# Transposing the first normalisation's tiles by DMA on SyncE's queue instead of by TensorE and VectorE

## The chip, the cores and the metric

The kernel runs on the 8 cores of one Trainium2 chip. Every core runs the same program on its own slice of the tokens and exchanges nothing with the others. The metric is device time in microseconds of the slowest core. Engines are named as the profile names them: PE is TensorE, DVE VectorE, ACT ScalarE, POOL GpSimd, SP SyncE; SP does nothing here but issue DMAs.

## The reference

One layer of a post-norm transformer on x of shape (4, 2048, 2048), in float32:

```python
x = layernorm(x + attention(x, w_qkv, b_qkv, w_out, b_out))   # 16 heads of 128, causal
x = layernorm(x + ffn(x, gate, up, down))                     # I = 8192, weights 8 bit
# ffn: (silu(h @ Wg.T) * (h @ Wu.T)) @ Wd.T, W = (w - 128) * scale per output row
# layernorm: (x - mean) / sqrt(var + 1e-5), no gain, no bias
```

Two cores share one of the four sequences. Each computes the output of 1024 tokens (8 tiles of 128) and, for attention, the keys and values of all 2048.

## The kernel before

The program is written engine by engine: each of the five engines has one block with its instructions in order, and semaphores tie them together. There is no scheduler; the order in the code is the order on the engine. It runs through these stages:

1. Projections of q, k, v and attention, head by head (to about 830 us of the span).
2. Output projection and first normalisation, by tile t of 128 tokens. TensorE multiplies the heads' outputs by the output weights (L813, 64 matmuls per tile, in two halves; three pairs of PSUM banks go round). GpSimd adds the bias to the residual tile `xt` that SP has loaded from `xq` (L306). VectorE adds the product (L551), takes statistics (L557, L559), ScalarE the root (L418), VectorE normalises in place (L563). GpSimd stores the normalised tile to `xn` for later (L309), ScalarE casts it to bf16 in `xnb` (L422), of which there are two buffers.
3. `transpose_xn(t)` on TensorE (L799): the bf16 tile of 128 tokens by 2048 features is transposed in 16 blocks of 128x128 into two PSUM banks `PX`, and `copy_xt(t)` on VectorE copies them (L528, two copies of 128x1024) into `XNT`, which holds the features on the partitions and all 1024 tokens along them. TensorE does the transposes of tile t-1 after the projection of tile t. VectorE does the copies of t-1 between the additions and the statistics of tile t.
4. Gate and up matmuls (L825) over `XNT`, 64 blocks `ic` of 128 inner features, each for both halves `th` of 512 tokens; after each eight blocks the down matmuls (L870, L884). For `ic == 0` the order is special: gate and up of the first token half, then the transposes of tile 7, then gate and up of the second half.
5. Second normalisation and output.

Around stage 2, SP's queue holds, in this order: the loads of the eight residual tiles (`xq`, three buffers), the loads of the first two blocks of down weights (`stg`), then gate/up and down weights block by block (`stg4`, `stg`). GpSimd's queue holds, between its additions, the stores of the normalised tiles. The buffers of `xt`, `xnb` and the later `HB` lie in one arena, `AWa`; `XNT` lies in the arena `AZa`.

Of the kernel before, what the change touches and what calls it, by code (L numbers as in the profile page):

```python
# [9 lines left out]
BF16 = mybir.dt.bfloat16  # L10
# [11 lines left out]
NQT = 8  # L22
# [40 lines left out]
def build_nc():  # L63
    nc = bass.Bass("TRN2", target_bir_lowering=False)
# [18 lines left out]
    with ExitStack() as es:  # L83
        ent = es.enter_context
# [12 lines left out]
        ident = ent(nc.sbuf_tensor("ident", [128, 128], BF16))  # L97
# [17 lines left out]
        ps = [ent(nc.psum_tensor(f"ps{i}", [128, 512], F32)) for i in range(8)]  # L115
        PTa = ps[3][:].bitcast(BF16)
        PTb = ps[4][:].bitcast(BF16)
        PX = [ps[6][:].bitcast(BF16), ps[7][:].bitcast(BF16)]


        c_dma = ent(nc.semaphore("c_dma"))
# [4 lines left out]
        wo_dma = [ent(nc.semaphore(f"wo_dma{i}")) for i in range(8)]  # L126
        xq_dma = [ent(nc.semaphore(f"xq_dma{i}")) for i in range(3)]
        xs_dma = [ent(nc.semaphore(f"xs_dma{i}")) for i in range(3)]
        xr_dma = [ent(nc.semaphore(f"xr_dma{i}")) for i in range(2)]
        gu_dma = [ent(nc.semaphore(f"gu_dma{i}")) for i in range(2)]  # L130
        wd_dma = [ent(nc.semaphore(f"wd_dma{i}")) for i in range(2)]
# [8 lines left out]
        pb_tr = ent(nc.semaphore("pb_tr"))  # L140
        av_mm = ent(nc.semaphore("av_mm"))
        op_mm = ent(nc.semaphore("op_mm"))
        tr_mm = ent(nc.semaphore("tr_mm"))
        g_mm = ent(nc.semaphore("g_mm"))
        u_mm = ent(nc.semaphore("u_mm"))
        dn_mm = ent(nc.semaphore("dn_mm"))
# [5 lines left out]
        xb_ok = ent(nc.semaphore("xb_ok"))  # L152
# [16 lines left out]
        mv_ok = ent(nc.semaphore("mv_ok"))  # L169
        rstd_ok = ent(nc.semaphore("rstd_ok"))  # L170
        xn_ok = ent(nc.semaphore("xn_ok"))
        xt_cp = ent(nc.semaphore("xt_cp"))
        u_cast = ent(nc.semaphore("u_cast"))
        h_ok = ent(nc.semaphore("h_ok"))
        acc_ok = ent(nc.semaphore("acc_ok"))
# [24 lines left out]
        XNT = reg(AZa, 0, 16384, BF16)  # L200
# [6 lines left out]
        xnb = [reg(AWa, 24576 + 4096 * i, 2048, BF16) for i in range(2)]  # L207
# [7 lines left out]
        @block.sync  # L215
        def _(e):
            for dst, src in ((bqkv_s, bqkv_d), (gsc_s, gsc_d), (usc_s, usc_d),
                             (mask_s, mask_d), (ident, ident_d)):
                e.dma_start(dst[:], src.ap()).then_inc(c_dma, 16)
            e.dma_start(wide[:], bass.AP(bout_d, 0, [[0, 128], [1, D]])).then_inc(wide_dma, 16)  # L220

            def load_gu(ic):
                if ic >= 2:
                    e.wait_ge(g_cast, ic - 1)
                    e.wait_ge(u_cast, ic - 1)
                e.dma_start(stg4[ic % 2][:], wgu_d.ap()[ic]).then_inc(gu_dma[ic % 2], 16)

            def load_wd(ic):
                if ic >= 2:
                    e.wait_ge(wd_cast, ic - 1)  # L230
                e.dma_start(stg[ic % 2][:], wd_d.ap()[ic]).then_inc(wd_dma[ic % 2], 16)

            load_gu(0)
            load_gu(1)
            for t in range(NQT):
                if t < 2:
                    e.wait_ge(pn_ok, NH * NQT)
                elif t == 2:
                    e.wait_ge(pa_tr, NH * NQT)
                    e.wait_ge(pb_tr, NH * NQT // 2)  # L240
                else:
                    e.wait_ge(xs_dma[t % 3], 16 * (t // 3))
                    e.wait_ge(xb_ok, t - 2)
                e.dma_start(xt[t % 3], xq_d.ap()[t]).then_inc(xq_dma[t % 3], 16)
            load_wd(0)
            load_wd(1)
            for ic in range(NIC):
                k = ic % 8
                if ic + 2 < NIC:
                    load_gu(ic + 2)  # L250
                if k < 4:
                    for n in (8 * (ic // 8) + 2 * k + 2, 8 * (ic // 8) + 2 * k + 3):
                        if n < NIC:
                            load_wd(n)
            e.wait_ge(yl_ok, 1)
            e.dma_start(y_d.ap()[NQT - 1, :, 1024:2048], YB[3][:, 1024:2048]).then_inc(yl_dma, 16)
            e.wait_ge(yl_dma, 16)
# [74 lines left out]
        def _(e):  # L332
# [83 lines left out]
            for t in range(NQT):  # L416
                e.wait_ge(mv_ok, t + 1)
                e.activation(std[:], mv[:, 1:2], AF.Sqrt, bias=c_eps[:]).then_inc(std_ok, 1)  # L418
                e.wait_ge(xn_ok, t + 1)
                if t >= 2:  # L420
                    e.wait_ge(tr_mm, 2 * (t - 1))
                e.activation(xnb[t % 2], xt[t % 3], AF.Identity).then_inc(xb_ok, 1)  # L422

            for ic in range(NIC):
# [34 lines left out]
        def _(e):  # L459
# [62 lines left out]
                        e.tensor_scalar_add(Oattn[:, h * 1024 + (j // 4) * 512: h * 1024 + (j // 4) * 512 + 512],  # L522
                                            ps[5][:], bqkv_s[:, 32 + h:33 + h]).then_inc(o_cp, 1)

            def copy_xt(t):
                for k in range(2):
                    e.wait_ge(tr_mm, 2 * t + k + 1)
                    e.tensor_copy(  # L528
                        XNT[:, k * 8192:(k + 1) * 8192].rearrange("p (c s) -> p c s", c=8)[:, :, t * 128:(t + 1) * 128],
                        PX[k].rearrange("p (c s) -> p c s", c=8)).then_inc(xt_cp, 1)  # L530

            def up_cast(ic):
                e.wait_ge(gu_dma[ic % 2], 16 * (ic // 2 + 1))
                if ic >= 2:
# [8 lines left out]
            for t in range(NQT):  # L543
                x = xt[t % 3]
                e.wait_ge(bias_ok, t + 1)
                for half in range(2):
                    m = 2 * t + half
                    e.wait_ge(op_mm, m + 1)
                    for b in range(2):
                        lo = half * 1024 + b * 512  # L550
                        e.tensor_tensor(x[:, lo:lo + 512], ps[2 * (m % 3) + b][:], x[:, lo:lo + 512],  # L551
                                        OP.add).then_inc(rs_ok, 1)
                if t:
                    copy_xt(t - 1)
                for b in range(4):
                    e.wait_ge(rs_ok, 4 * t + b + 1)
                    e.bn_stats(bst[:, 6 * b:6 * b + 6], x[:, b * 512:(b + 1) * 512]).then_inc(bn_ok, 1)  # L557
                e.wait_ge(bn_ok, 4 * t + 4)
                e.bn_aggr(mv[:], bst[:]).then_inc(mv_ok, 1)  # L559
                e.wait_ge(std_ok, t + 1)  # L560
                e.reciprocal(rstd[:], std[:]).then_inc(rstd_ok, 1)
                e.wait_ge(rstd_ok, t + 1)
                e.tensor_scalar(x, x, mv[:, 0:1], rstd[:], OP.subtract, OP.mult).then_inc(xn_ok, 1)  # L563
            copy_xt(NQT - 1)

            for ic in range(NIC):
                k = ic % 8
                e8 = ic // 8
                if ic == 0:
                    e.wait_ge(xs_dma[2], 32)  # L570
                    e.wait_ge(tr_mm, 2 * NQT)
                for th in range(2):
                    if th == 0:
                        e.wait_ge(u_mm, ic + 1)
# [85 lines left out]
        def _(e):  # L660
# [66 lines left out]
            for h in range(NH):  # L727
                vg = h // 2 + 1
                v0 = 4 * (h % 2)
                for j in range(NQT):  # L730
# [7 lines left out]
                    for kt in range(nkt):  # L738
                        tgt = PTa if kt < 8 else PTb
                        t = e.transpose(tgt[:, (kt % 8) * 128:(kt % 8) * 128 + 128],  # L740
                                        Pb2[n % 2][:, kt * 128:(kt + 1) * 128], ident[:])
# [48 lines left out]
            e.wait_ge(s_cp, S_PER_HEAD * NH)  # L790
            e.wait_ge(pj_ev, PROJ_GROUPS)

            def transpose_xn(t):
                e.wait_ge(xb_ok, t + 1)
                for k in range(2):
                    if t:
                        e.wait_ge(xt_cp, 2 * (t - 1) + k + 1)
                    for c in range(8):
                        r = e.transpose(PX[k][:, c * 128:(c + 1) * 128],  # L799
                                        xnb[t % 2][:, (k * 8 + c) * 128:(k * 8 + c + 1) * 128], ident[:])  # L800
                        if c == 7:
                            r.then_inc(tr_mm, 1)

            for t in range(NQT):
                for half in range(2):
                    m = 2 * t + half
                    if m >= 3:
                        e.wait_ge(rs_ok, 2 * (m - 3) + 2)
                    for ac in range(NH):
                        if m == 0 and ac % 2 == 0:  # L810
                            e.wait_ge(wo_dma[ac // 2], 16)
                        for b in range(2):
                            r = e.matmul(ps[2 * (m % 3) + b][:],  # L813
                                         Oattn[:, ac * 1024 + t * 128: ac * 1024 + t * 128 + 128],
                                         WoT[:, ac * 2048 + half * 1024 + b * 512: ac * 2048 + half * 1024 + b * 512 + 512],
                                         start=(ac == 0), stop=(ac == NH - 1))
                            if ac == NH - 1 and b == 1:
                                r.then_inc(op_mm, 1)
                if t:
                    transpose_xn(t - 1)  # L820

            def proj_gu(ic, w, bank, ths, sem):
                for dc in range(NDC):
# [7 lines left out]
            for ic in range(NIC):  # L831
# [4 lines left out]
                e.wait_ge(g_cast, ic + 1)  # L836
                if ic == 0:
                    e.wait_ge(rs_ok, 4 * NQT)
                    e.wait_ge(xt_cp, 2 * (NQT - 1))
                    e.wait_ge(u_cast, 1)  # L840
                    proj_gu(0, 0, 0, [0], None)
                    proj_gu(0, 1, 2, [0], None)
                    transpose_xn(NQT - 1)
                    e.wait_ge(xt_cp, 2 * NQT)
                    proj_gu(0, 0, 0, [1], g_mm)
                    proj_gu(0, 1, 2, [1], u_mm)
                    continue
# [106 lines left out]
```

## Time and profile before

| | |
|---|---|
| median of three runs | 2313.28 us (2312.98, 2313.28, 2492.36) |
| the profiled execution | 2311.25 us |
| its span on the slowest core (core 0) | 2309.7 us |
| spans of the eight cores | 2298.9 to 2309.7 us |
| mean granted clock of TensorE | 0.984 to 0.987 |
| busy: PE, weight loads, DVE, ACT, POOL | 95%, 51%, 38%, 30%, 4% of the span |

All rows are of core 0. Stage 2 runs from 831 us to the seam with stage 4 at about 970 us. Times in timelines, windows and the chain are microseconds from the start of the span.

### The profile page before, as it was taken

The page shows a single profiled execution, that of the slowest core. Times are in us where ns is not written, and L with a number is a line of the kernel's source. Part 1 is how long each engine was busy: PE and PEld are TensorE (multiplying, and loading weights), DVE is VectorE, ACT ScalarE, POOL GpSimd, SP SyncE. Part 2 cuts the span into 40 slices and gives each one's busy share as a digit, 9 for nine tenths or more (in the row PEclk, how much of TensorE's full clock was granted, in tenths as well). Part 3 has the DMA queues.
Part 4 walks back from the last instruction along what each step waited for, and adds up shares of the span by engine and source line. Part 5 has one row for each costly group of instructions (what it writes and reads, how often), then busy time and mean ns, then how long its engine had stood idle before and what let it go on. Part 6 is the DMA issues. An engine that isn't in the chain of part 4 may idle for free.

```text
span 2309.7 us, 33359 instructions; the slowest of 8 cores (2298.9 to 2309.7 us)
## 1 busy us (share of the span) xinstructions
PE 2198.4 (95%) x12808; PEld 1178.8 (51%) x13024; DVE 872.9 (38%) x1851; ACT 682.6 (30%) x788; POOL 89.2 (4%) x101
## 2 busy tenths in 40 slices
PE   2899999999999879999999999999999999999996
PEld 1566766676667534444444444444444444444442
DVE  0155555555555645412213213223214123123556
ACT  0243434343443421241231230320330420511415
POOL 2000000000000123100000000000000000000000
PEclk9999999999999889999999999999999999999998
DMA  9613122222121464420020120110110110200413
GB/s 168 94 20 56 20 38 38 38 38 38 19 50 26 62 151 146 157 87 19 19 73 19 37 64 10 38 63 10 55 55 1 60 51 1 83 28 1 146 37 146
DMA packets 40730, 130.47 MB, mean 56 GB/s; under 512 B 4224, under 2 KB 12416, under 8 KB 35328
## 3 DMA queue, kind: packets, MB, share of 16 engines
q0 software_dynamic: 19984, 67.64, 14.0%
q1 hardware_dynamic: 20592, 60.69, 8.1%
q8 instruction: 108, 1.77, 0.3%
q14 instruction: 46, 0.38, 0.1%
HBM read 153.48 MB, written 16.78 MB: 74 GB/s over the span
## 4 chain that ended last, share of the span: by engine, by line
PE 94%; DMA 2%; issue 1%; DVE 1%; POOL 0%; another core or an unknown queue 0%; ACT 0%; DVEq 0%; POOLq 0%; ACTq 0%
PE ps L825 38%; PE ps L884 16%; PE ps L672 10%; PE ps L698 9%; PE ps L813 5%; PE ps L686 5%; PE ps L740 3%; PE ps L782 3%; PE ps L715 2%; PE ps L870 2%; DMA AXa<-xkv 2%; DMA wst<-wqk 0%; DVE AWa L498 0%; PE ps L799 0%
## 5 line engine op out<-in xcount | busy, mean ns | idle before, releaser
L825 PE MATMUL ps<-AZa,wst 128*128 128x512 bf16 x4014 | 881.1, 379 | 7.5 <-DVE AZa L528 3.3
L825 PEld LDWEIGHTS ps<-AZa,wst 128*128 128x128 bf16 x4096 | 400.6, 98 | 486.2 <-issue 3.3
L884 PE MATMUL ps<-AZa,AWa 128*128 128x512 bf16 x1755 | 386.0, 379 | 1.9
L430 ACT ACTIVATE gsb<-ps,gsc_s 128x512 f32<-128x512 f32 x128 | 80.9, 683 | 933.7 <-PE ps L825 933.7
L576 DVE SCALAR_TENSOR_TENSOR AWa<-ps,usc_s,gsb 128x512 bf16<-128x512 f32 x128 | 90.2, 747 | 699.8 <-PE ps L825 699.8
L884 PEld LDWEIGHTS ps<-AZa,AWa 128*128 128x128 bf16 x1792 | 175.3, 98 | 211.5
L672 PE MATMUL ps<-AXa,wst 128*128 128x512 bf16 x1006 | 235.2, 385 | 47.3 <-DMA AXa<-xkv 41.2
L698 PE MATMUL ps<-wst,AXa 128*128 128x256 bf16 x2048 | 233.4, 273 | 0.9 <-DMA wst<-wv 0.2
L698 PEld LDWEIGHTS ps<-wst,AXa 128*128 128x128 bf16 x2048 | 200.3, 98 | 30.1 <-issue 0.6
L601 DVE TENSOR_TENSOR AXa<-ps,AXa 128x512 f32<-128x512 f32 x192 | 130.5, 690 | 189.5 <-PE ps L884 167.2
L672 PEld LDWEIGHTS ps<-AXa,wst 128*128 128x128 bf16 x1024 | 101.2, 99 | 167.6 <-issue 54.0
L355 ACT ACTIVATE AWa<-AWa,negm 128x256 f32<-128x256 f32 (+7 forms) x128 | 159.5, 1246 | 19.0 <-DVE negm L486 19.0
L511 DVE COPY AWa<-ps 128x1024 bf16<-128x1024 bf16 (+3 forms) x128 | 75.4, 589 | 203.5 <-PE ps L740 203.5
L402 ACT ACTIVATE wst<-stg,c 128x2048 bf16<-128x2048 uint8 x64 | 127.9, 2000 | 0.7 <-DMA stg<-wgu 0.7
L411 ACT ACTIVATE AZa<-stg,c 128x2048 bf16<-128x2048 uint8 x64 | 124.3, 1994 | 0.0
L474 DVE TENSOR_SCALAR_CACHE_REDUCE AWa<-ps 128x512 f32<-128x512 f32 x192 | 124.1, 684 | 0.4 <-PE ps L715 0.3
L813 PE MATMUL ps<-AXa,AZa 128*128 128x512 bf16 x500 | 113.6, 386 | 9.4 <-DMA AXa<-wout 7.3
L478 DVE CUSTOM_DVE_ANT_0 AWa<-ps,mask_s 128x256 f32<-128x256 f32 (+1 forms) x128 | 71.0, 555 | 134.1 <-PE ps L715 133.9
L686 PE MATMUL ps<-AXa,wst 128*128 128x512 bf16 (+1 forms) x544 | 116.1, 367 | 0.0
L498 DVE TENSOR_SCALAR AWa<-AWa,rvec 128x256 bf16<-128x256 f32 (+7 forms) x128 | 105.0, 820 | 0.4
L337 ACT ACTIVATE AZa<-ps,bqkv_s 128x512 bf16<-128x512 f32 x64 | 44.0, 687 | 203.2 <-PE ps L672 203.2
L740 PE MATMUL ps<-ident,AWa 128*128 128x128 bf16 x1152 | 88.0, 223 | 16.2 <-DVE AWa L498 16.1
(74 smaller groups left out, 1163.6 us busy)
## 6 DMA issues: line engine op xcount, KB each, us to landing
stg<-wgu SPq DMA_DIRECT2D x64, 512.0 KB, 3.6
wst<-wqk POOLq DMA_DIRECT2D x32, 512.0 KB, 6.1
stg<-wd SPq DMA_DIRECT2D x64, 256.0 KB, 2.6
AXa<-xkv POOLq DMA_DIRECT2D x16, 512.0 KB, 47.2
wst<-wv POOLq DMA_DIRECT2D x8, 1024.0 KB, 8.1
AXa<-wout POOLq DMA_DIRECT2D x8, 1024.0 KB, 31.0
AWa<-xq SPq DMA_DIRECT2D x8, 1024.0 KB, 5.5
xn<-AWa POOLq DMA_DIRECT2D x8, 1024.0 KB, 4.2
```

Source lines behind the costliest of these rows:

```text
L355: e.activation(S32[s][:, 0:L], S32[s][:, 0:L], AF.Exp, bias=negm[:, s:s + 1], accum_out=sums[:, s:s + 1]).then_inc(ex_ok, 1)
L402: e.activation(wbf[2 * (ic % 2)], stg4[ic % 2][:, 0:2048], AF.Identity, bias=c128[:]).then_inc(g_cast, 1)
L411: e.activation(WD[:, (ic % 8) * 2048:(ic % 8 + 1) * 2048], stg[ic % 2][:], AF.Identity, bias=c128[:]).then_inc(wd_cast, 1)
L474: e.tensor_scalar(dst, ps[(c - 1) % 3][:, 0:nn], 0.0, -3.0e38, OP.add, OP.max, accum_out=mx4[:, 4 * s + kc:4 * s + kc + 1]).then_inc(s_cp, 1)
L601: e.tensor_tensor(acc, ps[4 * (t % 2) + b][:], acc, OP.add).then_inc(acc_ok, 1)
L672: m = e.matmul(ps[6 + n % 2][:], WK[:, dc * 128:(dc + 1) * 128], Xbkv[:, dc * 2048 + c * 512: dc * 2048 + c * 512 + 512], start=(dc == 0), ...
L686: m = e.matmul(ps[6 + n % 2][:, 0:(b - a) * 128], WQ[:, dc * 128:(dc + 1) * 128], own, start=(dc == 0), stop=(dc == NDC - 1))
L698: m = e.matmul(ps[6 + n % 2][:, t * 256:(t + 1) * 256], Xbkv[:, dc * 2048 + (2 * c + t) * 128: dc * 2048 + (2 * c + t) * 128 + 128], WV[:, ...
L740: t = e.transpose(tgt[:, (kt % 8) * 128:(kt % 8) * 128 + 128], Pb2[n % 2][:, kt * 128:(kt + 1) * 128], ident[:])
L813: r = e.matmul(ps[2 * (m % 3) + b][:], Oattn[:, ac * 1024 + t * 128: ac * 1024 + t * 128 + 128], WoT[:, ac * 2048 + half * 1024 + b * 512: ...
L825: r = e.matmul(ps[bank + th][:], wbf[w][:, dc * 128:(dc + 1) * 128], XNT[:, dc * 1024 + th * 512: dc * 1024 + th * 512 + 512], start=(dc = ...
L884: r = e.matmul(ps[bank][:], HB[:, kk * 1024 + t * 128: kk * 1024 + t * 128 + 128], WD[:, kk * 2048 + b * 512: kk * 2048 + b * 512 + 512], ...
```

## The change

TensorE's `transpose_xn`, VectorE's `copy_xt`, the two PSUM tiles `PX` and the semaphores `tr_mm` and `xt_cp` go. In their place SP issues one transposing DMA for each tile, from `xnb` straight to the tile's columns of `XNT`, once ScalarE's cast is done. These stand on SP's queue between the loads of the residual tiles: three loads ahead, then by turns transpose t and load t+3, then the last transposes, then the weight loads. Two semaphores `xt_dma`, one for each buffer of `xnb`, count them. ScalarE's cast of tile t waits for the DMA of tile t-2. Gate and up of the first token half wait for the DMAs of tiles 0 to 3, of the second half for all eight.

```diff
-        PX = [ps[6][:].bitcast(BF16), ps[7][:].bitcast(BF16)]
...
+        xt_dma = [ent(nc.semaphore(f"xt_dma{i}")) for i in range(2)]
...
             load_gu(0)
             load_gu(1)
-            for t in range(NQT):
+            def load_xq(t):
                 if t < 2:
                     e.wait_ge(pn_ok, NH * NQT)
...
                     e.wait_ge(xs_dma[t % 3], 16 * (t // 3))
                     e.wait_ge(xb_ok, t - 2)
                 e.dma_start(xt[t % 3], xq_d.ap()[t]).then_inc(xq_dma[t % 3], 16)
+            for t in range(3):
+                load_xq(t)
+            for t in range(NQT):
+                e.wait_ge(xb_ok, t + 1)
+                e.dma_start(XNT.rearrange("p (c s) -> p c s", c=16)[:, :, t * 128:(t + 1) * 128],
+                            xnb[t % 2], transpose=True).then_inc(xt_dma[t % 2], 16)
+                if t + 3 < NQT:
+                    load_xq(t + 3)
             load_wd(0)
             load_wd(1)
...
                 e.wait_ge(xn_ok, t + 1)
                 if t >= 2:
-                    e.wait_ge(tr_mm, 2 * (t - 1))
+                    e.wait_ge(xt_dma[t % 2], 16 * (t // 2))
                 e.activation(xnb[t % 2], xt[t % 3], AF.Identity).then_inc(xb_ok, 1)
...
-                if t:
-                    copy_xt(t - 1)
...
-            copy_xt(NQT - 1)
...
                 if ic == 0:
                     e.wait_ge(xs_dma[2], 32)
-                    e.wait_ge(tr_mm, 2 * NQT)
+                    for i in range(2):
+                        e.wait_ge(xt_dma[i], 64)
...
-                if t:
-                    transpose_xn(t - 1)
...
                     e.wait_ge(rs_ok, 4 * NQT)
-                    e.wait_ge(xt_cp, 2 * (NQT - 1))
+                    for i in range(2):
+                        e.wait_ge(xt_dma[i], 32)
                     e.wait_ge(u_cast, 1)
                     proj_gu(0, 0, 0, [0], None)
                     proj_gu(0, 1, 2, [0], None)
-                    transpose_xn(NQT - 1)
-                    e.wait_ge(xt_cp, 2 * NQT)
+                    for i in range(2):
+                        e.wait_ge(xt_dma[i], 64)
                     proj_gu(0, 0, 0, [1], g_mm)
                     proj_gu(0, 1, 2, [1], u_mm)
```

On TensorE the seam between the last projection (L813), the transposes (L799) and gate and up (L825) reads before:

```order
L813 MATMUL ps<-AXa,AZa 128x512 [waits rs_ok]
L813 MATMUL ps<-AXa,AZa 128x512 x31
L799 MATMUL ps<-ident,AWa 128x128 [waits xb_ok,xt_cp]
L799 MATMUL ps<-ident,AWa 128x128 x7
L799 MATMUL ps<-ident,AWa 128x128 [waits xt_cp]
L799 MATMUL ps<-ident,AWa 128x128 x7
L825 MATMUL ps<-AZa,wst 128x512 [waits g_cast,rs_ok,xt_cp,u_cast]
L825 MATMUL ps<-AZa,wst 128x512 x31
L799 MATMUL ps<-ident,AWa 128x128 [waits xb_ok,xt_cp]
L799 MATMUL ps<-ident,AWa 128x128 x7
L825 MATMUL ps<-AZa,wst 128x512 [waits xt_cp]
L825 MATMUL ps<-AZa,wst 128x512 x31
```

and now, where L799 is the projection and L809 gate and up:

```order
L799 MATMUL ps<-AXa,AZa 128x512 [waits rs_ok]
L799 MATMUL ps<-AXa,AZa 128x512 x31
L809 MATMUL ps<-AZa,wst 128x512 [waits g_cast,rs_ok,xt_dma0,xt_dma1,u_cast]
L809 MATMUL ps<-AZa,wst 128x512 x31
L809 MATMUL ps<-AZa,wst 128x512 [waits xt_dma0,xt_dma1]
L809 MATMUL ps<-AZa,wst 128x512 x31
```

The transposes are gone, those between the projections of earlier tiles too, and gate and up wait for the DMAs instead of the copies.

On SP's queue the loads of residual tiles 2 to 7 and the first weight loads read before:

```order
L244 DMA AWa<-xq 128x2048 [waits pa_tr,pb_tr]
L244 DMA AWa<-xq 128x2048 [waits xs_dma0,xb_ok]
L244 DMA AWa<-xq 128x2048 [waits xs_dma1,xb_ok]
L244 DMA AWa<-xq 128x2048 [waits xs_dma2,xb_ok]
L244 DMA AWa<-xq 128x2048 [waits xs_dma0,xb_ok]
L244 DMA AWa<-xq 128x2048 [waits xs_dma1,xb_ok]
L231 DMA stg<-wd 128x2048 x2
L226 DMA stg<-wgu 128x4096 [waits g_cast,u_cast]
```

and now:

```order
L242 DMA AWa<-xq 128x2048 [waits pa_tr,pb_tr]
L247 DMA_TRANSPOSE AZa<-AWa 128x16x128 [waits xb_ok]
L242 DMA AWa<-xq 128x2048 [waits xs_dma0,xb_ok]
L247 DMA_TRANSPOSE AZa<-AWa 128x16x128 [waits xb_ok]
L242 DMA AWa<-xq 128x2048 [waits xs_dma1,xb_ok]
...
L247 DMA_TRANSPOSE AZa<-AWa 128x16x128 [waits xb_ok] x3
L229 DMA stg<-wd 128x2048 x2
L226 DMA stg<-wgu 128x4096 [waits g_cast,u_cast]
```

Each load of a residual tile from the fourth on has a transposing DMA ahead of it, and the weight loads have three.

## Rows read from the trace of the kernel before

**Rows 1.** The page, section 4: the chain that ended last, by engine and line.

```profile
PE 94%; DMA 2%; issue 1%; DVE 1%; POOL 0%; another core or an unknown queue 0%; ACT 0%; DVEq 0%; POOLq 0%; ACTq 0%
PE ps L825 38%; PE ps L884 16%; PE ps L672 10%; PE ps L698 9%; PE ps L813 5%; PE ps L686 5%; PE ps L740 3%; PE ps L782 3%; PE ps L715 2%; PE ps L870 2%; DMA AXa<-xkv 2%; DMA wst<-wqk 0%; DVE AWa L498 0%; PE ps L799 0%
```

**Rows 2.** Busy time by stretch: a middle tile and most of the stage.

```profile
core 0: us, PE busy (x) PEld busy (x) DVE busy (x) ACT busy (x) POOL busy (x), PEclk, DMA share, GB/s
873.00:887.00 14.00, 13.95 (x77) 6.81 (x77) 7.22 (x12) 2.21 (x2) 5.11 (x2) 1.00 0.42 152
857.00:951.00 94.00, 93.48 (x498) 45.51 (x507) 51.76 (x86) 15.29 (x15) 30.72 (x13) 1.00 0.37 135
```

**Rows 3.** The chain in order of time: start us, length us, what.

```profile
928.04 0.89 PE ps L799 x16
...
942.75 0.89 PE ps L799 x16
...
948.01 9.46 PE ps L813 x43
```

**Rows 4.** The timeline: start, length, engine, line, operation, [idle before <- releaser].

```profile
863.02 1.91 ACT L422 ACTIVATE AWa<-AWa 128x2048 bf16<-128x2048 f32 x1 [1.81 <-DVE AWa L563]
...
957.29 1.06 PE L799 MATMUL ps<-ident,AWa 128*128 128x128 bf16 x16
957.56 1.29 DVE L551 TENSOR_TENSOR AWa<-ps,AWa 128x512 f32<-128x512 f32 x2 [5.62 <-PE ps L813]
958.76 1.28 DVE L528 COPY AZa<-ps 128x1024 bf16<-128x1024 bf16 x2
959.96 2.46 DVE L557 BATCH_NORM_STATS2 bst<-AWa 128x6 f32<-128x512 f32 x4
...
960.51 6.85 PE L825 MATMUL ps<-AZa,wst 128*128 128x512 bf16 x31 [2.17 <-DVE AZa L528]
...
965.05 1.91 ACT L422 ACTIVATE AWa<-AWa 128x2048 bf16<-128x2048 f32 x1 [1.87 <-DVE AWa L563]
965.44 0.53 POOL L311 DMA_DIRECT2D xn<-AWa  x1 [13.96 <-DVE AWa L563]
965.96 0.53 POOL L312 DMA_DIRECT2D wide<-dsc  x1
...
969.36 0.59 PE L825 MATMUL ps<-AZa,wst 128*128 128x512 bf16 x2 [1.09 <-DVE AZa L528]
```

**Rows 5.** DMA issues over the whole span: count, KB each, median us to landing.

```profile
stg<-wgu SPq DMA_DIRECT2D x64, 512.0 KB, 3.6
...
AWa<-xq SPq DMA_DIRECT2D x8, 1024.0 KB, 5.5
xn<-AWa POOLq DMA_DIRECT2D x8, 1024.0 KB, 4.2
...
bqkv_s<-bqkv SPq DMA_DIRECT2D x1, 24.0 KB, 1.8
```

**Rows 6.** DMA queues, 0 to 30 us: packets, MB, share of 16 engines.

```profile
q0 software_dynamic: 2260, 2.77, 66.8%
```

**Rows 7.** DMA issues from 857 to 951 us, columns as in rows 5.

```profile
stg<-wgu SPq DMA_DIRECT2D x1, 512.0 KB, 7.0
```

**Rows 8.** Busy time by stretch around two of TensorE's stalls, columns as rows 2.

```profile
837.30:844.50 7.20, 0.00 (x0) 0.00 (x0) 0.00 (x0) 0.00 (x0) 4.88 (x2) 0.70 1.01 322
844.50:850.50 6.00, 5.93 (x15) 2.12 (x16) 1.29 (x2) 0.00 (x0) 4.11 (x1) 0.50 0.09 40
...
958.40:960.40 2.00, 0.00 (x0) 0.13 (x2) 2.00 (x4) 0.00 (x0) 0.00 (x0) 1.00 0.00 0
```

**Rows 9.** The timeline again: the residual tile 7, and the cast of block 2.

```profile
925.59 0.33 SPq L244 DMA_DIRECT2D AWa<-xq  x1
...
936.61 4.53 POOL L306 TENSOR_TENSOR AWa<-AWa,wide 128x2048 f32<-128x2048 f32 x1
...
950.65 1.29 DVE L551 TENSOR_TENSOR AWa<-ps,AWa 128x512 f32<-128x512 f32 x2 [0.28 <-PE ps L813]
...
975.50 2.00 ACT L402 ACTIVATE wst<-stg,c 128x2048 bf16<-128x2048 uint8 x1
```

More of the change, by code:

```diff
@@ L142, in build_nc @@
         op_mm = ent(nc.semaphore("op_mm"))
-        tr_mm = ent(nc.semaphore("tr_mm"))
         g_mm = ent(nc.semaphore("g_mm"))
@@ L171, in build_nc @@
         xn_ok = ent(nc.semaphore("xn_ok"))
-        xt_cp = ent(nc.semaphore("xt_cp"))
         u_cast = ent(nc.semaphore("u_cast"))
@@ L523, in _ @@
                                             ps[5][:], bqkv_s[:, 32 + h:33 + h]).then_inc(o_cp, 1)
[L525 to L530, printed above, removed]
             def up_cast(ic):
@@ L791, in _ @@
             e.wait_ge(pj_ev, PROJ_GROUPS)
-            def transpose_xn(t):
-                e.wait_ge(xb_ok, t + 1)
-                for k in range(2):
-                    if t:
[L797 to L802, printed above, removed]
             for t in range(NQT):
@@ L818, in _ @@
                                 r.then_inc(op_mm, 1)
-                if t:
-                    transpose_xn(t - 1)
             def proj_gu(ic, w, bank, ths, sem):
```

## The prediction

> **What bounds the kernel now.** I read the chain that ended last first: 94% of the span is TensorE, and the transposes of the first normalisation are not among its larger lines; output projection (L813) is 5% of it, gate and up (L825) 38% [rows 1]. So the change touches one stage of about 140 us and the seam behind it. Next the stretches: from 857 to 951 us TensorE is busy 93.48 of 94 us at full clock while the DMA engines work 0.37 of the time [rows 2]. One tile of this stage takes 14.7 us (928.04 to 942.75 from transposes to transposes), and inside it the 16 transposes hold TensorE's chain 0.89 us [rows 3]. Then the seam, in order of time: the last projection matmul ends at 957.5 [rows 3], the transposes of tile 6 follow, TensorE waits to 960.51 for the copies, runs the first half of gate and up (31 recorded matmuls, 6.85 us), transposes tile 7 and goes on with the second half at 969.36 [rows 4]. The two waits for copies are 2.17 and 1.09 us [rows 4]. The chain of tile 7 that sets the end is VectorE's additions from 957.56, two copies of tile 6 (1.28), statistics 2.46, root, reciprocal and normalisation, ScalarE's cast 1.91 that ends at 966.96 [rows 4].
>
> **What is removed from the path.** Six groups of transposes (tiles 0 to 5) stand before the last projection matmul, 6 x 0.89 = 5.4 us [rows 3]. VectorE's 1.28 us of copies of tile 6 stand between its additions (end 958.85) and its statistics (start 959.96): 1.2 us off the tile-7 chain, allowing for overlap of the two records [rows 4]. So tile 7's bf16 copy is ready at 966.96 - 5.4 - 1.2 = 960.4. The other copies lie beside projection matmuls, VectorE is busy about 7 of 14 us: nothing. The first half of gate and up needs only tiles 0 to 3, so it starts when the additions are done, about 953.6, and ends about 960.5. From there everything hangs on one number: X, the time from issue of tile 7's transposing DMA to its landing. The second half starts at 960.4 + X; it started at 969.36. Without the DMA's cost the change would be worth 9.0 us.
>
> **What is added: X.** The trace of before has no transposing DMA; I bound it. Below: one 512 KB load on the same queue lands in 3.6 us; a floor lower still is the 24 KB load, 1.8 us [rows 5]. Above: the destination of one tile is 128 x 16 runs of 128 bf16, 256 B each, 2048 runs, 128 on each of 16 engines if they spread evenly (an assumption: the trace of before can't show it). In the first 30 us the software queue moved 2260 packets of 1.2 KB on average in 66.8% of 16 engines' time: 0.668 x 16 x 30 / 2260 = 0.142 us a packet [rows 6]. 128 x 0.142 = 18.2 us. Between ends that far apart I take the geometric mean of 3.6 and 18.2, 8.1 us for a tile alone (call it T): the pieces are smaller than any row's, so the load is too cheap, but they are plain on-chip moves and the crowded start is too dear. At tile 7 the transfer meets the 1 MB store of the tile and the 1 MB load of the scale, issued just ahead of it [rows 4]; a load of 512 KB took 7.0 us where it met such traffic in the stage, 3.6 in the median [rows 5, 7]: I add 2 of those 3.4, as that load had two others ahead on its own queue too. X = 10.1, the second half starts at 970.5, 1.1 us later than before.
>
> TensorE's wait ahead of the second half grows from 1.1 to about 10 us. In the trace a stall of 2.0 us (958.4 to 960.4) left the granted clock at 1.00, the half behind it ran at full speed; behind the stall of 7.2 us at 837.3 the granted clock was 0.50 (1.2 GHz) for 6.0 us [rows 8], and 1.00 in the tiles behind [rows 2]. Six us at half speed lose 2.9 us. Sum: 1.1 + 2.9 = **+4.0 us**.
>
> **Queues and waits.** SP now issues, in order, transpose t, load t+3. A load waits in addition for nothing that it didn't wait for, but its packets go behind the transpose's: the load of tile t+3 lands up to T later. It is needed by POOL's addition; for tile 7 the load was issued at 925.6, POOL added at 936.6 to 941.1, and VectorE first used it at 950.65 [rows 9]: some 9 us of slack plus POOL's own wait, so T = 8.1 costs nothing. POOL's chain over two tiles (addition 4.53, store 4.2, load 5.5, and T) [rows 5, 9] is 14.2 + T against two tiles of 13.8, loose to T = 13. ScalarE's cast of tile t waits for transpose t-2, issued two tiles earlier (27.6 us): loose. SP's loads of down weights and of gate/up block 2 were issued at about 926 and now follow transpose 7, at about 960.7; block 2 is first cast at 975.50, 6.1 us after the second half starts and behind its activations, so with 3.6 to 7.0 us from issue it lands in time [rows 4, 5, 7, 9]. If X grows, that cast moves by the same amount. The DMA engines hold 0.42 of 14 us in a middle tile, 5.9 us for a load and a store, 2.95 each [rows 2]; with T = 8.1 they hold 14.0 of 13.8 us. That is the edge: behind it the stage is bound by DMA. With the engines never idle from the first transpose on (tile 0 is cast at 864.9 [rows 4]), 5 loads, 7 stores at 2.95 and 8 T end at 900.3 + 8T; this passes 960.4 + T + 2 at T = 8.9, and above it each further us of T costs 8.
>
> **A rule against a row.** The nearest load says 3.6 us, the nearest small packets 18.2. The Trainium skill, page "VectorE: DVE Perf Modes", section "The three transpose paths", gives the DMA path 1309 ns for a 128x128 bf16 block beside 390 on TensorE; by an estimate from it, 16 blocks in a row would be 20.9 us a tile, which is the losing rival's side. The same skill, "Advanced Engine Details and Errata", section "X-Bar Transpose (TRN2)", says that transposing transfers are about as fast as plain ones, which would put T at the load's 3.6 and make the change a small gain. No row of this trace decides between them, and the sum above goes by neither.
>
> **The rivals.**
> (a) *The transfer is cheap*, T from 3.6 to 5 and none to all of the 2 us added, so X from 3.6 to 7: second half at 964.0 to 967.4, that is -5.4 to -2.0, less up to 2.9 if a stall of that length already costs the clock. In device time 2308 to 2314. For it: same bytes, same queue as the 3.6 us load. Against: pieces of 256 B and the store beside it.
> (b) *The DMA engines become the bound*, T from 8.9 to 14: 900.3 + 8T goes from 971.5 to 1012.3, and with 2.9 of clock +5 to +46 us: 2318 to 2359. For it: 0.42 already used in each tile. Against: T is a landing time, and the part of it that is latency leaves the engines free for the others, so the shares need not add.
> (c) *Slower than before*, the same mechanism past T = 14: at T = 18.2 the last transpose lands at 900.3 + 145.6 = 1045.9, +76.5 and +2.9: 2313.3 + 79.4 = 2393. If only the transposes queue on themselves and the five loads beside them (3 us each), it is 864.9 + 145.6 + 15 = 1025.5, +59: 2372. The point from which it decides is T = 14 (+46 us, 2%). The place is the wait between the two halves of the first gate and up group, with projection matmuls stalling for late loads earlier.
> (d) *The change doesn't do what it says*: if a transposing DMA is broken up in issue, SP holds the loads longer; or TensorE's transposes had been free anyway. The instruction order shows them gone from TensorE, and the 0.89 us in the chain shows that they weren't free. 2313.
>
> **How the numbers follow.** The profiled execution took 2311.25 (span 2309.7 and about 1.5 around it), the median of three runs was 2313.28; the change is added to the median, since this is compared. Likeliest: T from 5 to 8.9, +4.0 at its middle, 2313.3 + 4.0 = **2317**, its own range 2311 (T = 5 and no loss of clock: 967.4, -2.0) to 2320 (T = 8.9, +4.8, and 2 us for the guess of what traffic adds), chance 0.37. Rival (a) 0.20, (b) 0.25, (c) 0.16, (d) 0.02. The range runs from the cheap rival's gain, 2308, to the end of (b), 2359; what is left out is (c), 0.16, and a little of (a). A measurement of this kernel can tell about 2%, 46 us, from no change. All that the change could free is 9.0 us, so faster by over 2% is 0.01; slower by over 2% is (c), 0.16; within 2% 0.83.
>
> **What would show it.** The transposing DMA's time to landing: 8 alone, 10 for tile 7; 4 would mean (a), over 9 (b). The stage's tile 13.8 us where it was 14.7, last projection matmul ending at about 952.1 instead of 957.5. The first half of gate and up from about 953.6, with a wait behind it of about 10 us, put down to DMA, and half clock for some 6 us after it. DMA share of a middle tile near 1.0. VectorE some 11 us less busy (16 copies of 0.68) [rows 4], TensorE's 128 transposes gone. In (b) and (c) projection matmuls wait (DMA, POOL or VectorE at the end of the chain) and the tile is longer than 14.7. The forecast is wrong in its base if the second half waits for something other than the landing, or if the loads behind the transposes are what stalls.

## The result and the profile after

The changed kernel takes 2329.03 us in the median of four runs (2326.48 to 2334.44), the kernel before beside it 2313.37. The ratio is 1.0071, 95% interval 1.0048 to 1.0095: slower by 0.7%, 15.7 us, well inside 2%. The forecast was 2317 with a range of 2308 to 2359. The profiled execution's slowest core is now core 2 with a span of 2326.1 us; the eight cores spread from 2303.2 to 2326.1, where they spread from 2298.9 to 2309.7. In some executions of every kernel one die runs at a lower clock and the time is longer: medians below are of all executions, ratios, intervals and times of single executions of the others alone.

The page of the changed kernel, sections 3 and 4 and the first line of 5 (L809 is gate and up, L799 the projection, L247 the transposing DMA):

```profile
q1 hardware_dynamic: 37232, 64.88, 9.6%
...
PE 93%; DMA 3%; issue 1%; DVE 1%; another core or an unknown queue 0%; POOL 0%; ACT 0%; DVEq 0%; ACTq 0%; POOLq 0%; SPq 0%
PE ps L809 38%; PE ps L869 16%; PE ps L669 10%; PE ps L695 9%; PE ps L799 5%; PE ps L683 5%; PE ps L737 3%; PE ps L779 3%; PE ps L712 2%; PE ps L855 2%; DMA AXa<-xkv 2%; DMA AZa<-AWa 1%; DVE AWa L504 0%; DMA wst<-wqk 0%
...
L809 PE MATMUL ps<-AZa,wst 128*128 128x512 bf16 x4015 | 882.5, 379 | 29.4 <-DMA AZa<-AWa 23.3
```

The hardware queue went from 20592 to 37232 packets, 16640 more, or 2080 for a tile: about the 2048 pieces of 256 B assumed. "DMA AZa<-AWa", the transposing DMA, is new in the chain with 1% of the span [rows 1], and 23.3 us of TensorE's idle time ahead of L809 are put down to it. The instruction by itself:

```profile
L247 SPq DMA_TRANSPOSE AZa<-AWa x8: 3556/3724/7065, 865.8 to 961.2; - x8
...
  PE ps L809: 23.3, 1
...
DMA to landing us min/median/max: 5.4/5.4/23.7
```

Six of the eight land in 5.4 to 5.5 us, the first in 7.3. One takes 23.7, and it is tile 7's, the only one that TensorE waits for. The timeline of the seam on that core, columns as in rows 4:

```profile
954.72 7.07 PE L809 MATMUL ps<-AZa,wst 128*128 128x512 bf16 x32 [1.86 <-DVE AWa L550]
...
959.25 1.91 ACT L428 ACTIVATE AWa<-AWa 128x2048 bf16<-128x2048 f32 x1 [1.87 <-DVE AWa L560]
959.65 0.53 POOL L317 DMA_DIRECT2D xn<-AWa  x1 [13.24 <-DVE AWa L560]
960.17 0.53 POOL L318 DMA_DIRECT2D wide<-dsc  x1
965.45 1.05 POOL L326 DMA_DIRECT2D AWa<-xn  x2 [4.75 <-DMA xn<-AWa]
968.35 1.05 SPq L229 DMA_DIRECT2D stg<-wd  x2
...
985.07 25.20 PE L809 MATMUL ps<-AZa,wst 128*128 128x512 bf16 x107 [23.29 <-DMA AZa<-AWa]
```

Up to 961.8 all goes as planned: a first wait of 1.86 us instead of 2.17, then the first half in 7.07 us. Then TensorE stands for 23.3 us. Ahead of the transpose's packets lie the store of tile 7 (L317) and the load of the down scale (L318), and two more loads of 1 MB, the re-loads of normalised tiles (L326), come in at 965.45 while it runs. Busy time by stretch on this core, columns as in rows 2:

```profile
873.00:887.00 14.00, 13.89 (x64) 6.37 (x65) 6.92 (x13) 2.21 (x2) 5.12 (x2) 1.00 0.72 220
...
961.80:985.00 23.20, 0.00 (x0) 0.00 (x0) 0.00 (x0) 0.00 (x0) 1.05 (x2) 0.54 1.05 206
978.00:980.00 2.00, 0.00 (x0) 0.00 (x0) 0.00 (x0) 0.00 (x0) 0.00 (x0) 0.50 1.03 114
980.00:982.00 2.00, 0.00 (x0) 0.00 (x0) 0.00 (x0) 0.00 (x0) 0.00 (x0) 0.50 1.33 71
...
986.00:991.00 5.00, 4.91 (x20) 2.08 (x20) 0.00 (x0) 0.94 (x1) 0.00 (x0) 0.83 0.08 31
991.00:996.00 5.00, 5.00 (x25) 2.25 (x23) 2.38 (x3) 4.99 (x5) 0.00 (x0) 1.00 0.00 0
```

A middle tile is undisturbed, with a DMA share of 0.72 (0.42 before, rows 2). Over the whole stall the DMA engines are booked full and move 206 GB/s, near its end 71 to 114. Behind it the granted clock is 0.50 to 986 us, averages 0.83 over the next 5 us and is then back at 1.00. The landing of tile 7 differs from core to core: 14.8, 16.9, 23.7, 17.1, 11.5, 18.8, 14.8 and 20.8 us on cores 0 to 7.

### The profile page after: what moved, and what is told of

It is laid out like the page before. It is cut to its first block, busy times and chain, and to the rows that moved or that the text cites. A ratio compares the mean times of both kernels' runs of the same rounds, so it can differ in the third digit from the quotient of the medians.

```text
span 2326.1 us, 33070 instructions; the slowest of 8 cores (2303.2 to 2326.1 us)
## 1 busy us (share of the span) xinstructions
PE 2194.9 (94%) x12682; PEld 1173.2 (50%) x12896; DVE 863.3 (37%) x1835; ACT 682.6 (29%) x788; POOL 89.2 (4%) x101
## 3 DMA queue, kind: packets, MB, share of 16 engines
q1 hardware_dynamic: 37232, 64.88, 9.6%
## 4 chain that ended last, share of the span: by engine, by line
PE 93%; DMA 3%; issue 1%; DVE 1%; another core or an unknown queue 0%; POOL 0%; ACT 0%; DVEq 0%; ACTq 0%; POOLq 0%; SPq 0%
PE ps L809 38%; PE ps L869 16%; PE ps L669 10%; PE ps L695 9%; PE ps L799 5%; PE ps L683 5%; PE ps L737 3%; PE ps L779 3%; PE ps L712 2%; PE ps L855 2%; DMA AXa<-xkv 2%; DMA AZa<-AWa 1%; DVE AWa L504 0%; DMA wst<-wqk 0%
## 5 line engine op out<-in xcount | busy, mean ns | idle before, releaser
L809 PE MATMUL ps<-AZa,wst 128*128 128x512 bf16 x4015 | 882.5, 379 | 29.4 <-DMA AZa<-AWa 23.3
L809 PEld LDWEIGHTS ps<-AZa,wst 128*128 128x128 bf16 x4096 | 401.0, 98 | 509.9 <-issue 27.8
L799 PE MATMUL ps<-AXa,AZa 128*128 128x512 bf16 x501 | 112.9, 386 | 9.8 <-DMA AXa<-wout 7.8
```

What stands on the lines that cost most here:

```text
L799: r = e.matmul(ps[2 * (m % 3) + b][:], Oattn[:, ac * 1024 + t * 128: ac * 1024 + t * 128 + 128], WoT[:, ac * 2048 + half * 1024 + b * 512: ...
L809: r = e.matmul(ps[bank + th][:], wbf[w][:, dc * 128:(dc + 1) * 128], XNT[:, dc * 1024 + th * 512: dc * 1024 + th * 512 + 512], start=(dc = ...
```

## The experiments

Theory A: all of the loss is the landing of tile 7's transpose, and its cause is the traffic of GpSimd's queue at that place. Rival B: that transfer is slow by itself or because of the weight loads behind it on SP's queue. Rival C: transposes disturb the loads and stores of the whole stage. The first eight runs stand beside the kernel before at 2311.69 us (first four) and 2310.19 us (second four).

**GpSimd's loads held back** (the store of tile 7 is not).

```diff
             e.dma_start(xn_d.ap()[NQT - 1], xt[(NQT - 1) % 3]).then_inc(...)
+            for i in range(2):
+                e.wait_ge(xt_dma[i], 64)
             e.dma_start(wide[:], bass.AP(dsc_d, 0, [[0, 128], [1, D]])).then_inc(dsc_dma, 16)
```

> The changed kernel, but GpSimd waits for all eight transposing DMAs before it issues the 1 MB load of the down scale and the re-loads of the normalised tiles (1 MB each). The store of tile 7 stays ahead. Theory A (the last transposing DMA takes 11.5 to 23.7 us where the others take 5.4 because it shares the DMA engines with some 3 MB of GpSimd's loads, none of which the others meet): tile 7's transpose lands in about 5.5 us on every core, as at tiles 0 to 6; the second half starts 3.5 us earlier than in the kernel before the change, less up to 2 for the clock: device time 2310 to 2312, some 17 us under the changed kernel. Rival B (a transpose at the end of the stage is slow by itself, or because of the weight loads that follow it on SP's queue): it still takes over 11 us and the time stays at 2325 to 2331.

Measured: 2309.58 us, ratio 0.9985 (0.9965 to 1.0004) to the kernel before, 19 us under the changed kernel's median (17.8, taken from the kernel before beside each). Tile 7 lands in 5.3 to 5.5 us on all eight cores. The timeline of the seam on its slowest core (7), then a stretch behind it, columns as in rows 2:

```profile
959.00 3.73 SPq L247 DMA_TRANSPOSE AZa<-AWa  x1
962.79 1.04 SPq L229 DMA_DIRECT2D stg<-wd  x2
...
964.62 1.87 PE L811 MATMUL ps<-AZa,wst 128*128 128x512 bf16 x4 [5.07 <-DMA AZa<-AWa]
```

```profile
964.70:968.70 4.00, 4.00 (x10) 1.35 (x10) 0.00 (x0) 0.00 (x0) 1.59 (x3) 0.50 0.92 274
```

B falls: the weight loads still follow directly, and the landing is 5.5. TensorE's stall of 5.07 us still leaves it at the lower clock, 0.50, for the 4 us shown and 0.72 on average in the 3.3 behind them: close to 3 us lost of the 3.5 that the earlier start gains. (Measured is 2.1 to the good, with an interval that holds no change; the 1.5 between is not explained.)

**Tile 7 on TensorE, tiles 0 to 6 by DMA.**

```diff
-            for t in range(NQT):
+            for t in range(NQT - 1):
                 e.wait_ge(xb_ok, t + 1)
                 e.dma_start(XNT...[:, :, t * 128:(t + 1) * 128], xnb[t % 2], transpose=True)...
...
+    (TensorE's 16 transposes of tile 7 and VectorE's two copies, as in the kernel before)
```

> Tiles 0 to 6 by transposing DMA as in the change, tile 7 by TensorE's transposes and VectorE's copies as before it. Theory A: the only loss of the change lies at tile 7, and what it frees (six groups of transposes of 0.89 us and 1.2 us of VectorE's copies) comes out in full: 2313.4 - 6.6 = about 2307. Rival C (transposing DMAs delay the loads and stores beside them in the stage, and part of the loss comes from there): 2312 or more.

Measured: 2305.05 us, 6.6 under the kernel before, which is what A gave; the ratio of the runs is 0.9976 (0.9947 to 1.0005), so that its interval just holds no change. C falls for the stage. The timeline of core 0 shows a second wait of 1.45 us where there was 1.09:

```profile
951.30 1.06 PE L841 MATMUL ps<-ident,AWa 128*128 128x128 bf16 x16
952.37 1.29 DVE L567 COPY AZa<-ps 128x1024 bf16<-128x1024 bf16 x2 [3.61 <-PE ps L841]
953.81 21.53 PE L819 MATMUL ps<-AZa,wst 128*128 128x512 bf16 x99 [1.45 <-DVE AZa L567]
```

**A dose of traffic on GpSimd's queue.**

```diff
+                    if t - 1 in (2, 3):
+                        e.dma_start(xd_d.ap()[t - 1], xt[(t - 1) % 3])...
+                    if t - 1 == 5:
+                        e.dma_start(dmy[:], xq_d.ap()[0, :, 0:1024])...
```

> The changed kernel with extra traffic on GpSimd's queue: behind the store of tiles 2 and 3 a second 1 MB store of the same tile to a spare buffer, behind the store of tile 5 a 512 KB load into a spare tile. Tiles 0, 1, 4 and 6 have only their own store. Theory A as sharing by packets (GpSimd's queue has packets of 8 KB, the transpose 256 B; while the other queue has work the transpose gets little): transposes of tiles 2 and 3 land about 2.5 us later (1 MB at some 400 GB/s), 8 us, tile 5 about 1.3 later, the others 5.4. If only loads that write on-chip memory disturb a transpose: tiles 2 and 3 stay at 5.4 and tile 5 moves. If neither moves, neither size nor direction of the traffic is the cause, and the re-loads of just stored data or two cores of a pair are.

Measured, in one execution of 2328.93 us, landing on core 4, tiles 0 to 7: 7.2, 5.5, 9.7, 8.1, 5.4, 7.1, 5.4, 24.4 us; the other seven cores give the same within 0.3 us up to tile 6, and 11.2 to 27.7 at tile 7. DMA issues on core 4 around tile 3 (one store more), and around tile 4 (none):

```profile
xn<-AWa POOLq DMA_DIRECT2D x1, 1024.0 KB, 4.9
xd<-AWa POOLq DMA_DIRECT2D x1, 1024.0 KB, 6.9
AZa<-AWa SPq DMA_TRANSPOSE x1, 8.1
```

```profile
xn<-AWa POOLq DMA_DIRECT2D x1, 1024.0 KB, 4.6
AZa<-AWa SPq DMA_TRANSPOSE x1, 5.4
```

One megabyte more ahead costs 2.7 us at tile 3 and 4.2 at tile 2, half a megabyte of load 1.7. Stores and loads both count. Traffic that is queued ahead costs its own drain time, the same on all cores. (The difference between tiles 2 and 3 is not explained.)

**Control: the kernel before with the same loads held back** until its first gate group is done (`e.wait_ge(g_mm, 1)` ahead of the scale's load).

> Control: the kernel before the change with the down scale's load and the re-loads held back until the first gate group is done. Theory A: these loads cost the kernel before nothing, since nothing on its path there is a DMA: 2313 within 1.5 us. If it is faster by more than that, part of what the held loads give in the changed kernel has nothing to do with the transposes.

Measured: 2311.36 us, ratio 0.9991 (0.9972 to 1.001). The loads cost the kernel before nothing; they cost only beside a transposing DMA.

**Only the re-loads held; only the scale's load held.** In the first the wait for `xt_dma` stands between the scale's load and the re-loads, in the second the scale's load moves behind the two re-loads and waits there.

> The changed kernel with only the two 1 MB re-loads of normalised tiles held back until all transposes have landed; the 1 MB load of the down scale stays just behind the store of tile 7. The dose run gave 2.7 us of landing time for 1 MB more in front (5.4 to 8.1). Sharing alone: tile 7's transpose lands in 8.1 us on all cores, time about 3 us over the kernel with both held (2309.6): 2312 to 2313. If the scale's load is the one that hurts by more than its size: 11 us or more, spread over the cores, 2320 or more.

> The changed kernel with only the 1 MB load of the down scale held back; the re-loads of normalised tiles 0 and 1 are issued as soon as the store of tile 7 has landed, some 4 us after the transpose's issue. Sharing alone: most of the transpose is through by then, landing 5.5 to 7 us, time 2310 to 2312. If the re-loads bring the cores' spread: 10 us or more on some cores and 2316 or more.

Measured: 2312.1 us (ratio 1.0009, 0.9998 to 1.0021) with the scale's load free, landing 8.4 to 9.5 us on the eight cores: sharing by size, 3.0 to 4.0 for this megabyte. And 2307.67 us (0.9989, 0.9977 to 1.0) with the re-loads free, landing 5.3 to 5.5. On core 1 of the first and core 5 of the second:

```profile
L247 SPq DMA_TRANSPOSE AZa<-AWa x8: 3734/3877/7440, 863.2 to 958.7; - x8
...
DMA to landing us min/median/max: 5.5/5.5/9.5
```

```profile
L247 SPq DMA_TRANSPOSE AZa<-AWa x8: 3759/3879/3932, 863.7 to 959.2; - x8
...
DMA to landing us min/median/max: 5.5/5.5/7.3
```

(The 7.3 is tile 0.) Neither load alone does the damage. The scale's load delays the transpose by 3 to 4 us, and that puts it in the way of the re-loads, which come in when the store has landed, some 4 us after the transpose's issue; without the delay it is all but done by then (on core 5 they are issued at 963.03, 1.7 us ahead of its landing).

**The weight loads moved ahead** on SP's queue, from behind transpose 7 to behind transpose 4.

```diff
+                if t == NQT - 4:
+                    load_wd(0)
+                    load_wd(1)
+                    load_gu(2)
```

> The changed kernel with the two loads of down weights and that of gate/up block 2 (1 MB in all) moved on SP's queue from behind transpose 7 to behind transpose 4; GpSimd's loads stay where they are. Theory A, that only the traffic on the other queue counts: tile 7 lands in 11 to 24 us as in the changed kernel, 2325 to 2331. Rival B: the weights behind it on the same queue take part, landing falls to 8 to 13 us on all cores and the time to 2313 to 2318.

Measured: 2323.83 and 2326.20 us, ratio 1.0066 (1.0047 to 1.0085); landing 12.4, 18.4, 11.1, 22.2, 15.9, 13.9, 11.1, 22.5 us. B falls once more: the queue's own loads have no part in it.

**Both ideas together: loads held, and two blocks of the first half.** TensorE does gate and up of the first 512 tokens for blocks 0 and 1 before it asks for tile 7.

```diff
                     proj_gu(0, 0, 0, [0], None)
                     proj_gu(0, 1, 2, [0], None)
...
+                    proj_gu(1, 2, 4, [0], None)
+                    proj_gu(1, 3, 6, [0], None)
                     (wait for tile 7)
                     proj_gu(0, 0, 0, [1], g_mm)
                     proj_gu(0, 1, 2, [1], u_mm)
+                    proj_gu(1, 2, 4, [1], g_mm)
+                    proj_gu(1, 3, 6, [1], u_mm)
...
```

> GpSimd's loads held back as in the first experiment, and TensorE does gate and up of the first 512 tokens for blocks 0 and 1 (14 us) before it asks for tile 7. The transpose lands 12.6 us after that stretch's start in the first experiment (952.5 to about 964.6 on the profiled core), so TensorE never waits for it and the clock stays at full: 8.9 us under the kernel before, 2311.7 - 8.9 = 2303, and 2 under the hybrid. If something else then ends last (GpSimd's or ScalarE's work for block 2), 2305 to 2309.

Measured: three runs give 2299.80 to 2299.96 us, ratio 0.9957 (0.9939 to 0.9976): faster than both kernels. All of TensorE's waits from 940 to 1010 us on core 0:

```profile
PE ps L811 <- DVE AWa L552: 1.9, 1, 1.9
```

TensorE does not wait for a DMA at all there. Expected were 8.9 us less, measured some 10.

Beside the last four runs the kernel before itself took 2333.65 to 2335.72 us in eleven executions and 2309.8 in two, since a few cores at a time took some 25 us more. So these four are read from the landing time of each core.

**One re-load beside it; re-loads of the input instead.** In the first the second re-load waits for the transposes; in the second the re-loads read `xq` in place of `xn`, so that its last addition adds the input instead of the normalised tile.

> The changed kernel with its scale load where it was, but only one of the two 1 MB re-loads free to run beside the last transpose; the second waits for it. With neither free the transpose landed in 8.4 to 9.5 us, with both in 11.1 to 27.7. If each megabyte adds its 2.7 us: 11 to 12.2 on all cores with this one, and no spread. If it is the two together that bring the spread: 9 to 11 us. If one is enough for it: 11 us on some cores and over 15 on others, 2320 or more.

> The changed kernel whose re-loads read the input tiles of the same shape instead of the normalised tiles that were stored some microseconds to a tenth of a millisecond earlier (the last addition then adds the wrong residual; the work is the same). If the spread of 11 to 27 us comes from reading back what was just stored: landing 11 to 13 us on all cores, 2314 to 2316. If it comes from the two reads being in flight beside the transpose, whatever they read: 11 to over 20 as before, 2324 to 2330.

Measured, landing on cores 0 to 7: 21.0, 18.6, 11.2, 20.9, 13.4, 21.7, 15.5, 14.5 us with one re-load, and 20.0, 15.7, 11.2, 21.8, 12.3, 16.3, 16.4, 15.2 us with re-loads of the input. (Times 2319.43 at the least for the first, 2346.51 for the second; neither says anything beside this spread of the kernel before.) One re-load is enough, and it isn't what was just stored. The best core of each takes 11.2 us: 5.4 and nearly 3 for each of two megabytes. What comes on top, up to 10.6 us, is not of that kind. DMA issues of the first on core 5 from 957 to 979 us and on core 2 from 949 to 961.6, ahead of the re-load that is held:

```profile
AWa<-xn POOLq DMA_DIRECT2D x1, 1024.0 KB, 17.7
...
AZa<-AWa SPq DMA_TRANSPOSE x1, 21.7
```

```profile
AWa<-xn POOLq DMA_DIRECT2D x1, 1024.0 KB, 6.6
...
AZa<-AWa SPq DMA_TRANSPOSE x1, 11.2
```

Same program, same instructions, and on one core the transpose takes 21.7 us instead of 11.2 and the re-load that joined it 17.7 instead of 6.6.

**The changed kernel with two blocks of the first half**, nothing held back.

> The changed kernel with two blocks of the first half ahead of the second half, nothing held back. The extra 7 us of matmuls cover that much of the wait, so a transpose that lands in 11 to 14 us costs nothing and one of 24 still some 10 us: 7 us under the changed kernel, 2317 to 2322. If the cause were not the landing of tile 7, the order would change nothing: 2325 to 2330.

Measured: 2316.20, 2318.35, 2319.82 and 2321.85 us in its four fastest runs, the others 2333.92 and up; ratio 0.9993 (0.9949 to 1.0038), of no use here. Landing 11.1 to 24.7 us, and TensorE's wait 3.77 us on core 2 (11.1), 17.38 on core 4 (24.7): the wait is the landing less a constant, 7 us shorter than in the changed kernel. That is the expectation's mechanism.

**The kernel before with the same order.**

> The kernel before the change, transposes on TensorE, with the same new order: gate and up of the first half for blocks 0 and 1, then tile 7's transposes (into two other free PSUM banks). It tells how much of the 10 us that the combined version gained belongs to the order. Saved: most of the second wait for copies; the first, of 2.2 us for additions and copies of tile 6, stays, and the transposes' 8 x 0.89 stay: 1 us less than the kernel before, 2309 to 2310. If it comes to 2303 or less, the order does it all and the DMA adds nothing.

Its times (2334.12 and 2334.96) say nothing beside the kernel before's 2334. The timeline of core 0 does, whose span of 2299.9 us is not one of the long ones:

```profile
950.65 13.76 PE L826 MATMUL ps<-AZa,wst 128*128 128x512 bf16 x62 [2.16 <-DVE AZa L529]
964.25 1.06 PE L800 MATMUL ps<-ident,AWa 128*128 128x128 bf16 x16
964.96 1.29 DVE L529 COPY AZa<-ps 128x1024 bf16<-128x1024 bf16 x2 [9.93 <-PE ps L800]
966.40 28.87 PE L826 MATMUL ps<-AZa,wst 128*128 128x512 bf16 x130 [1.09 <-DVE AZa L529]
```

From first to second half are 15.75 us against 8.85 in rows 4; the 6.9 us more are the block of 32 matmuls. Both waits, 2.16 and 1.09, are still there, as each follows its transposes directly. The order alone gives nothing (I had expected 1 us). Of the 10 us of the combined version none is the order's alone, and with the DMA but without the order it was 2.

## Why the prediction came out as it did

- **What is freed: right.** Projection tiles take 13.8 us (918.43 to 932.25 between VectorE's additions of one half), the first half starts at 954.60 on core 0, 109.2 us behind the start of its undisturbed projection (845.42), before 115.9 (844.57 to 960.51): 6.8 us earlier, 6.9 were forecast. The hybrid's 6.6 us show the same without the rest.
- **T, the transpose alone: too dear.** 8.1 us were taken, 5.4 or 5.5 are measured in the median of every core of the changed kernel. The number of packets was right, their price was not: in the middle of a tile, 1871 packets took 116.9% of 16 engines for 2.4 us, 24 ns each, where the software queue's 142 ns had been the upper end.

```profile
q1 hardware_dynamic: 1871, 0.50, 116.9%
```

- **The 2 us for the traffic at tile 7: this is the step that failed.** They stood for a store and one load. Measured is 3.0 to 4.0 for the scale's load, and the two re-loads (L326, before the change L320) were missing from the sum. In the kernel before they start at 971.22, when nobody waits for a DMA; the prediction had not asked what starts while X runs. X was put at 10.1 us and is 11.5 to 23.7. The two errors of T and of the traffic cancel in part: with 5.4, 3.5 and one re-load's 2.7 the sum would have been about the 11.2 to 11.5 us of the best core.
- **That the slowest core counts was not in the sum.** A transfer with a spread of 12 us over eight cores costs the device nearly its largest value: holding it to 5.5 everywhere gave back 17.8 us, about the 18.2 by which core 2's was longer than that.
- **The clock: right, or a little dear.** 2.9 us were put down. After its stall core 0 ran 4.9 us at a granted clock of 0.54, 2.3 us lost; core 2's 0.50 to 986 us and 0.83 behind it (above) are about 1.3 lost. The stall of 5.07 us of the first experiment already cost some 3, where the one of 2.0 us in rows 8 cost nothing.
- **Queues and waits: no harm, and less than feared.** The DMA share of a middle tile is 0.72, not 1.0: of 14 us a transpose adds 4.2 to the 5.9 of rows 2, less than its landing of 5.4, and the 8.1 of T was taken as engine time in full. No projection matmul waits, and block 2's cast is in time. SP holds each transpose 3.7 us in issue where a load took 0.33, as rival (d) had feared, but with no one behind it in need. Rivals (b) and (c), which made the stage DMA-bound, did not come; the point at T = 8.9 was never reached, so its price of 8 us for each stays unshown.
- **The total: right in sign and within the range, in part by luck.** The likeliest case gave +4.0 and ended at 2320; +15.7 came. The value lay only in the band of rival (b), whose mechanism did not come: what lengthened X was company at tile 7 that the prediction had left out, and the range was wide enough for it because of a DMA-bound stage that did not exist.

On the rule that was weighed: a transpose of 512 KB lands in 5.4 us where a load of 512 KB lands in 3.7. The Trainium skill, "Advanced Engine Details and Errata", "X-Bar Transpose (TRN2)", calls transposing transfers about as fast as plain ones: half as long again in landing here. The Trainium skill, "VectorE: DVE Perf Modes", "The three transpose paths", gives 1309 ns a block, by an estimate from it 20.9 us for 16 in a row: the 5.4 us measured for 16 blocks are 0.34 each, so that price is not one to multiply.

**What stays open** is what makes the spread. It needs a load that joins the transpose (held: 5.3 to 5.5 everywhere); loads queued ahead do not bring it (8.4 to 9.5 everywhere); one is enough; what it reads and the queue's own weight loads do not matter.

The packet records say more on which core is hit. On core 4 of the changed kernel (landing 11.5 us) SP's queue moved 1962 of the transpose's 2048 packets before 957.5 us, when the first packets of a re-load come; on core 2 (23.7 us) 1253 before 969. The DMA queues of core 4 from 954 to 957.5 us, then of core 2 from 966 to 969:

```profile
q1 hardware_dynamic: 1962, 0.50, 64.7%
```

```profile
q1 hardware_dynamic: 1253, 0.32, 54.3%
```

So it is on all 48 cores of the six kernels in which a re-load joins, counted at the first packet of a re-load: with at most 104 packets of the transpose still to go it lands in 11.1 to 14.1 us (14 cores), with 106 to 339 in 14.5 to 20.6 (19 cores), with 436 to 1007 in 18.8 to 27.7 (15 cores). It reads as a race between the transpose and the re-load. No run moved that point on purpose, so this is argued from the records and not shown by a test.

Behind that point the transpose's packets come rarely; they do not take longer. From 978 to 982 us the queues of core 2 read:

```profile
q1 hardware_dynamic: 250, 0.15, 104.1%
q0 software_dynamic: 36, 0.22, 13.9%
```

The mean of 266 ns a packet is made by 50 packets of 2 KB of the weight loads, at 1.26 us each; the transpose's 184 take 20 ns each, about as in a quiet tile, where 1835 of them ran in 2.4 us. Without weight loads behind the transpose the DMA engines are less than half busy while TensorE waits, and nearly idle near the end of the wait: core 7 of the kernel with the weights moved ahead (22.5 us), the queues from 966 to 979.6 us, then busy time by stretch:

```profile
q0 software_dynamic: 266, 1.92, 37.5%
q1 hardware_dynamic: 619, 0.15, 5.0%
```

```profile
975.00:979.00 4.00, 0.00 (x0) 0.00 (x0) 0.00 (x0) 0.00 (x0) 0.00 (x0) 0.50 0.12 47
```

Why the two transfers hold each other up with the engines free for them, why one core reaches the meeting point later than its neighbour, and whether the other core of a pair has a hand in it, no run here shows.

## What to carry to other kernels

A transfer that replaces work at a seam has to be priced with all that is in flight or will be started until it lands, on every queue, and not with its cost in the quiet middle of the stage: here 5.4 us alone, 11.1 to 27.7 in company with the loads, and the slowest of eight cores sets the time. Where other transfers can wait, hold them behind the one that is waited for (18 us here for a two-line wait); where independent matmuls are at hand, put them ahead of the wait as well, so that neither landing nor clock is paid (both together: 10 us below the kernel before). Or replace only the part that is covered: seven tiles of eight gave 6.6 us, with an interval that just holds no change.

## What the hardware showed unexpectedly

- A transposing DMA of 128 x 2048 bf16 landed in 5.3 to 5.8 us where only the tile's own store and load were about (up to 6.3 on two cores of one run), 7.2 to 7.4 for the first of a run, and occupied SP for 3.5 to 4.1 us in issue (6.3 to 7.9 with a megabyte more ahead of it).
- A megabyte queued ahead of it added 2.7 to 4.2 us; a 1 MB load that joined while it ran brought 11.2 to 21.7 us where it was 8.4 to 9.5 without, and was itself held up, 17.7 us for 6.6. Without weight loads behind the transpose the DMA engines were busy 0.12 of the time and moved 47 GB/s over 4 us near the end of such a wait.
- A stall of TensorE of 5.07 us left the granted clock at 0.50; one of 1.86 us did not.
